# Score and maximum products of four attentions, each issued as four products of 32 stationary columns

**Trace summary.** How to read it: one execution, slowest core, us unless ns; L and a number is a source line. 1 busy time by engine, 2 the same in 40 slices (tenths; PEclk the granted TensorE clock), 3 DMA queues, 4 the chain that set the end, 5 groups by cost and what they waited for, 6 DMA issues and landing times. The chain is left out here.

```text
span 3509.7 us, 57484 instructions
## 1 busy us (share of the span) xinstructions
PE 2877.6 (82%) x16958; PEld 1264.6 (36%) x16958; DVE 2231.6 (64%) x4445; ACT 1874.3 (53%) x3628; POOL 286.0 (8%) x520
## 2 busy tenths in 40 slices
PE   6799999678999999655188999986479999997591
PEld 3244444342333332322152444433213333333471
DVE  3677777148888887146638777735678888872112
ACT  5266565442777777435443666653427777775110
POOL 2000000011000000003121000000210000000103
PEclk8699999886999999878597999998769999999695
DMA  3522212211111111000023222200121111110341
GB/s 111 141 56 66 59 50 55 109 64 41 46 36 32 48 32 25 31 0 0 11 72 98 56 54 54 54 10 0 64 69 34 48 32 39 41 25 1 108 153 51
DMA packets 120193, 182.48 MB, mean 52 GB/s; under 512 B 32341, under 2 KB 89590, under 8 KB 120074
## 3 DMA queue, kind: packets, MB, share of 16 engines
q1 hardware_dynamic: 114250, 161.57, 16.7%
q10 hardware_dynamic: 4288, 15.21, 1.3%
q0 software_dynamic: 1536, 4.20, 0.4%
HBM read 147.83 MB, written 32.24 MB: 51 GB/s over the span
## 5 line engine op out<-in xcount | busy, mean ns | idle before, releaser
L967 ACT ACTIVATE x1a_probs<-x1a_scores 128x512 f32<-128x512 f32 (+1 forms) x832 | 424.6, 619 | 228.0 <-PE x1a_scores L852 227.8
L967 ACT ACTIVATE x0a_probs<-x0a_scores 128x512 f32<-128x512 f32 (+1 forms) x832 | 437.7, 599 | 197.5 <-PE x0a_scores L852 197.3
L1017 DVE TENSOR_REDUCE x1a_max_part<-x1a_ring 128x1 f32<-128x512 f32 x768 | 476.7, 682 | 88.5 <-PE x1a_ring L839 83.9
L1017 DVE TENSOR_REDUCE x0a_max_part<-x0a_ring 128x1 f32<-128x512 f32 x768 | 482.6, 683 | 73.7 <-PE x0a_ring L839 70.9
L967 ACT ACTIVATE a0a_probs<-a0a_scores 128x512 f32<-128x512 f32 (+3 forms) x640 | 305.7, 542 | 258.8 <-PE a0a_scores L859 192.7
L967 ACT ACTIVATE a1a_probs<-a1a_scores 128x512 f32<-128x512 f32 (+3 forms) x640 | 297.2, 543 | 199.1 <-PE a1a_scores L852 111.5
L839 PE MATMUL x1a_ring<-x1a_k_max,x1a_q_max 97*128 97x512 bf16 (+1 forms) x1024 | 323.2, 351 | 35.1 <-DMA x1a_k_max<-kx_parts 34.5
L839 PE MATMUL x0a_ring<-x0a_k_max,x0a_q_max 96*128 96x512 bf16 (+1 forms) x1024 | 322.9, 351 | 22.8 <-DMA x0a_k_max<-kx_parts 22.2
L852 PE MATMUL x1a_scores<-x1a_q_exp,x1a_k_exp 100*128 100x512 bf16 (+1 forms) x832 | 313.5, 385 | 19.5 <-ACT x1a_probs L967 8.8
L852 PE MATMUL x0a_scores<-x0a_q_exp,x0a_k_exp 99*128 99x512 bf16 (+1 forms) x832 | 310.3, 384 | 9.0 <-DMA x0a_q_exp<-x0a_max_row 4.6
L839 PE MATMUL a0a_ring<-a0a_k_max,a0a_q_max 96*128 96x512 bf16 (+3 forms) x640 | 219.0, 371 | 41.8 <-DMA a0a_band_m<-band_lines 24.6
(11 more groups left out here) (354 smaller groups left out, 3791.1 us busy)
## 6 DMA issues: line engine op xcount, KB each, us to landing
e1x_w<-in_L_ffn_W_dram SPq DMA_DIRECT2D x16, 1024.0 KB, 8.3
c_mask_lo<-in_mask_1x1xSxS_ff_dram ACTq DMA_DIRECT2D x2, 3202.0 KB, 24.2
x_mask_hi<-in_mask_1x1xSxS_ff_dram ACTq DMA_DIRECT2D x2, 3202.0 KB, 16.6
q_parts<-a_parts SPq DMA_DIRECT2D x48, 128.0 KB, 1.8
k_parts<-a_parts SPq DMA_DIRECT2D x48, 128.0 KB, 1.8
a0a_q_max<-q_parts SPq DMA_DIRECT2D x16, 192.0 KB, 2.9
a0a_q_max<-q_parts SPq DMA_DIRECT2D x48, 64.0 KB, 2.7
a0a_k_max<-k_parts SPq DMA_DIRECT2D x16, 192.0 KB, 3.1
```

Source lines behind the costliest of these rows:

```text
L967: act.activation(probs[(b * NG + g) % 2][kt - kts[0]][0:rows, lo:hi], scores[score_bank(n, b)][0:rows, lo - base:hi - base], ACT.Exp).then ...
L1017: dve.tensor_reduce(max_part[:, at, c:c + 1], bank[:, 0:w], op=ALU.max, axis=AX.X).then_inc(emptied, 1)
```

**Timings so far.**

| what | value |
|---|---|
| time, median of 3 (range) | 3516.41 us (3514.31 to 3516.92) |
| the profiled execution: time / span | 3511.73 us / 3509.7 us |
| mean granted TensorE clock | 0.895 |
| PE busy (share, instructions) | 2877.6 us (82%, 16958) |
| PEld busy | 1264.6 us (36%, 16958) |
| DVE busy | 2231.6 us (64%, 4445) |
| ACT busy | 1874.3 us (53%, 3628) |
| POOL busy | 286.0 us (8%, 520) |

**Reference program.**

```python
# layer 0, self-attention (rel: a bias by distance, 0 to 128)
scores = jnp.einsum('bhid,bhjd->bhij', q, k) + bias[None]
scores = jnp.where(causal[None, None], scores, -jnp.inf)
y = jnp.einsum('bhij,bhjd->bhid', jax.nn.softmax(scores, axis=-1), v)
# layer 0, cross-attention (the mask is all zero here)
logits = jnp.einsum('bhqd,bhkd->bhqk', qh, kh) / jnp.sqrt(jnp.float32(DEPTH)) + mask * -1000000000.0
out = jnp.einsum('bhqk,bhkd->bhqd', jax.nn.softmax(logits, axis=-1), vh)
# layer 1, self-attention
dots = jnp.where(causal[None, None], jnp.einsum('bhid,bhjd->bhij', q, k) * scale, -jnp.inf)
out = jnp.einsum('bhij,bhjd->bhid', jax.nn.softmax(dots, axis=-1), v)
# layer 1, cross-attention (queries and keys normalised per head, padded keys masked)
attn = jnp.where(padding_mask[:, None, None, :], jnp.einsum('bihd,bjhd->bhij', q, k), -jnp.inf)
ctx = jnp.einsum('bhij,bjhd->bihd', jax.nn.softmax(attn, axis=-1), v)
```

**Patch.** Each product in `unit` and `score`, and the small products that add the band to the scores, is issued as four products (three for the last key tile of 65 rows) whose stationary operand is 32 columns of the former one and whose result goes to 32 partitions of the same bank. The moving operand is the same for all four. The semaphore is raised by the last of the four. The products under `general` stay as they were; they do not run here, as the mask is zero.

```diff
@@ -836,8 +836,10 @@
                     w = hi - lo
                     for n, i in enumerate([at] if kind == "keys" else at):
-                        last = pe.matmul(bank[:, n * w:(n + 1) * w], q_max[b][0:rows_m, i * P:(i + 1) * P],
-                                         k_max[b][0:rows_m, lo:hi], start=True, stop=True, skip_group_check=True)
+                        for j in range(0, P, 32):
+                            last = pe.matmul(bank[j:j + 32, n * w:(n + 1) * w],
+                                             q_max[b][0:rows_m, i * P + j:i * P + j + 32], k_max[b][0:rows_m, lo:hi],
+                                             start=True, stop=True, skip_group_check=True, tile_position=(0, j))
@@ -849,19 +851,23 @@
                     at_least(pe, expd, h * NC + drained_by(n, b))
-                    last = pe.matmul(bank[0:rows, lo - base:hi - base], k_exp[b][0:rows_e, kt * P:kt * P + rows],
-                                     q_exp[b][0:rows_e, lo:hi], start=True, stop=True)
+                    for j in range(0, rows, 32):
+                        to = min(j + 32, rows)
+                        last = pe.matmul(bank[j:to, lo - base:hi - base], k_exp[b][0:rows_e, kt * P + j:kt * P + to],
+                                         q_exp[b][0:rows_e, lo:hi], start=True, stop=True, tile_position=(0, j))
                     if mode == "rel":
                         end = min((kt + 2) * P, T)
                         if lo < end:
                             x0, x1 = max(lo, kt * P), min(hi, end)
                             for t in range(PARTS):
-                                last = pe.matmul(bank[0:rows, x0 - base:x1 - base], flip[:, :],
-                                                 band_e[b][:, t, x0 - kt * P:x1 - kt * P], start=False,
-                                                 stop=True, skip_group_check=True)
+                                for j in range(0, rows, 32):
+                                    last = pe.matmul(bank[j:j + 32, x0 - base:x1 - base], flip[:, j:j + 32],
+                                                     band_e[b][:, t, x0 - kt * P:x1 - kt * P], start=False,
+                                                     stop=True, skip_group_check=True, tile_position=(0, j))
                     if mode == "tri" and lo == kt * P:
-                        last = pe.matmul(bank[0:rows, lo - base:lo - base + P], flip[:, :], bands[:, 0, :],
-                                         start=False, stop=True, skip_group_check=True)
+                        for j in range(0, rows, 32):
+                            last = pe.matmul(bank[j:j + 32, lo - base:lo - base + P], flip[:, j:j + 32], bands[:, 0, :],
+                                             start=False, stop=True, skip_group_check=True, tile_position=(0, j))
```

**Estimate beforehand.** The prediction took TensorE to bound the four attentions. Saving 77 us in the cross-attentions and 41 in the causal ones, less 11 for issue, gave 107 us less: 3410 us, range 3355 to 3520; faster 0.71, same 0.06, slower 0.23.

**Effect.** The edit cost 0.6% of the run time.

| kernel | device time, us | ratio to before (95% interval) |
|---|---|---|
| before, median of 8 | 3514.51 | |
| after, median of 8 (range) | 3533.9 (3525.75 to 3542.87) | 1.006 (1.0048 to 1.0072) |

The change makes the kernel 0.6% slower. In the attentions the profile after has these windows, with the same borders as the earlier trace rows; columns as there.

The account below looks back on a forecast made before the run.

Parts of the forecast that it names:

- the issue of narrow products: Attentions: products of 65 columns, about 28 ns apart, become bound by issue at 50; 512 of them cost 11 us.
- a burst of four starts within 0.05 us: Products with v: four start within 0.05 us, so four parts should stream in the 0.22 us of one.
- Bound by TensorE: All four attentions: TensorE is the bound, busy 584.78 us of 590 in the first cross-attention, 554.91 of 570 in the second.
- The drain around the product with v: Attentions: each event loses about 0.24 us between two array shapes, which goes once nearly all products share one shape.
- What of it lies on the path: Share of the saving that shortens the kernel: nearly all in cross-attentions (77 us), two thirds of 61 in causal ones (41).
- nearly everything has the shape of the product with v: Attentions after the change: almost all products share one array shape, so the 0.24 us per event go.
- two thirds of 1.9: Causal attentions, where TensorE waits more: two thirds of the saving counted, 41 of 61 us over 128 events in each.
- The strongest: Rival: four bf16 products side by side stream at half rate; some 5,000 products grow 0.22 us each, about 4,500 us.
- The milder one: Rival: the loss around v stays, being no matter of shape, and only issue is added: 3,530 us.

**Why the prediction was wrong.**

**The main cause.** The four-part products made TensorE's loop body of two heads 2.3 to 2.6 times as long (900 to 2276 products and weight loads in the first cross-attention), and the engine then stopped at each jump back to the loop's start. In that attention the first stop was 3.17 us, followed by some 9.6 us with the granted clock at 0.50 (1.2 GHz); that head took 42.5 us, where the heads in the same place of the pair without a stop take 34.9. With the changed kernel's loop written out, and nothing else touched, it took 3398.13 us instead of 3533.9. So the five jumps in each of four attentions cost about 136 us; the twenty heads behind them are together 143 us longer than the same heads in the written-out kernel. The kernel before, written out likewise, took 3507.58 against 3510.86, no measurable difference; and with its own old products but a loop body of six heads it took 3538.53, with a 3.78 us stop and the same half clock at the one jump in the first cross-attention. So the length of the body makes the stop, not the form of the products.

The Trainium skill, in Runtime: NRT & Kernel Launch, section Instruction fetch mechanics, says that TensorE's instruction memory holds 128 KiB or 2048 instructions, that loading ahead is sequential, and that a taken branch to a target outside of the current window of two pages forces its page to be loaded before execution goes on. The runs agree that a jump can cost a load: the looped changed kernel loaded 5.87 MB of instructions and the written-out one 5.03. The kernel before loaded 1.05 MB looped and 2.20 written out, so its short loop was not loaded again. As to the size, bodies of 868 to 1032 products and weight loads jumped back at no measurable cost. As an estimate from the 256 instructions that the Trainium skill gives for a block in the same section, a window of two holds 512, and these bodies would already reach outside of it; the measurement decides, and it goes with the 2048. Bodies of 2020 (with the other instructions of a loop on top) and more stopped, but for two with six heads in the second cross-attention, where the one jump showed no stop put down to "issue" (idle time without a wait that the profile sees) and cost 1.3 and 1.5 us. No run here looked for the exact bound.

**The step that failed.** The prediction summed what the array does (the time around the product with v, and the issue of narrow products) and came to 107 us less, 3410 us. It put the supply of instructions at nothing: from a burst of four starts within 0.05 us it took it that four times the instructions can be issued in the time of the one. Within straight code that holds, as the written-out kernel shows. What it did not ask is that the program is a loop, and how long its body becomes. This term was missing from the sum; it measured 136 us and turned a gain of 3.2% into a loss of 0.6%.

**Bound by TensorE: right for the cross-attentions.** The first cross-attention had TensorE busy for 584.78 us of 590. When its work per head shrank, the heads became shorter, from 37.2 to 34.6 us in the written-out kernel.

**The drain around the product with v: right, in mechanism and size.** The prediction said that 0.24 us are lost at each of 576 events and that they vanish once all products have one shape. In the trace after, the first product of an event starts 0.21 us after its neighbour (0.31 before) and the event holds the engine 0.86 us (1.00 before). The Trainium skill, in TensorEngine Tiling, section Tiling Modes, says that changing the mode drains the engine, and that changing only the tile does not; the trace agrees, at 0.24 us for the way there and back, while four parts that only change the tile take the 0.22 us of one product.

**What of it lies on the path: near in sum, by luck.** The written-out kernel, which is without the missing term, gained 113 us where 107 were predicted; but three terms were off, and they cancel. First, "nearly everything has the shape of the product with v" left out the products that turn the row maxima and the head's output. They are still issued whole, and now the change of shape falls on them: from neighbour to neighbour they took 0.27 and 0.66 us and take 0.50 and 0.92, some 0.5 us a head. So a head gained 2.6 us in the first cross-attention and 1.2 in the second, where 13 x 0.24 = 3.1 and 7 x 0.24 = 1.7 were counted. Second, the 11 us for the issue of narrow products did not come: 28 parts of 65 columns take 0.22 us, the seven whole ones took 0.21. Third, the causal attentions gained 1.65 and 1.85 us a head, where two thirds of 1.9 were counted; why so much of it reached the path there was not tried.

**The rivals named.** The strongest said that four bf16 products stream at half rate side by side, for 4,500 us (its own terms, 5,000 x 0.22 us, make some 4,600). That didn't happen: four parts of 512 columns took 0.22 us. The milder one said that the loss around v stays and only issue is added, for 3,530 us. The loss around v went, so the measured time came near this figure for another reason.

**Left open.** Why the idle time at a jump was 1.8 to 5.2 us long in different places, why it cost so little with six heads in the second cross-attention, and whether the operand loads of the next head, which run at the same moment (DMA share 0.46 in the stop), lengthen it, wasn't tried.

**What to carry to other kernels.**

Products whose stationary side is cut to the array shape of their neighbours cost nothing in streaming and save the drain between shapes: 0.24 us per visit here, 3.2% of the kernel with the loop written out. Products that are left in the old shape then pay it, here 0.23 to 0.26 us per visit. But a change that multiplies instructions must be counted per loop body as well as per engine: look for idle time put down to "issue", at equal distances. Growth of the instruction queue's bytes alone is no sign (the fastest kernel here loaded 5.03 MB); a loop that loads more than the same program written out is one. The first stop of 3 us on TensorE cost more than twice its length, since the clock fell behind it. Where the body has become too long, write the loop out or make its turns longer and fewer: that gave 3.2% and 2.5% here.

**What the runs showed of the hardware that was not expected.**

- The first jump back over a TensorE body of 2276 products and weight loads cost 3.17 us of standstill and, with the half clock after it, 7.6 us in all; over a body of 868 to 1032 it cost nothing measurable (0.9993, 0.9983 to 1.0002, when the jumps were removed).
- Whether the clock falls is a large part of the price: in the second cross-attention a jump with one idle time of 2.13 us left the clock at 1.00 and cost 1.5 us, while two idle times of 1.76 and 2.25 us close together were followed by 0.50 and a head 7.5 us longer.
- Narrow parts on four tiles start faster than the 50 ns for four that the prediction took as the bound of issue: 28 parts of 65 columns take 0.22 us to the next product, 31 ns for four, at the full clock.
- Single visits in another array shape cost as much as the visits of the product with v did: one product of 128 x 128 among parts of 32 columns takes 0.23 us more than among whole ones.
